# First attention of a two-layer decoder: another order of rotary, mixed values, turned keys and copies

### Which function is being tuned?

```python
h = rms_norm(layernorm(x), norm1_w)
q, k, v = heads(h @ w_qkv)
q, k = rope(rms_norm(q, q_scale)), rope(rms_norm(k, k_scale))
gamma = sigmoid(silu(h @ gg_w1) @ gg_w2)
w = softmax(where(causal, q @ k.T * 16 ** -0.5, -inf))
attn_out = w @ v                                   # goes on to w_o
q_mem = (w * 0.9 ** (i - j) * gamma[j]) @ k        # goes on to a small MLP
```

### Which lines change?

Only the order of calls changes; every instruction is the same. On TensorE the turned mix of tile k goes behind the turned keys, the turned queries and the gated keys of tile k+2. On ScalarE the copies of the masked keys and of the queries go ahead of the copy of the turned mix. On VectorE the rotary goes ahead of the mixed values' norm, the norm of x is made one tile further ahead and stands behind them, and the squares of tile 1 lose their place of their own.

```diff
--- before.py
+++ after.py
@@ -626,12 +626,12 @@
                     if k + 3 < NT:
                         gate_out(k + 3)
                         make_qkv(k + 3)
-                    if k >= 0:
-                        turn_mix(k)
                     if 0 <= k + 2 < NT:
                         turn_k(k + 2)
                         turn_q(k + 2)
                         gate_keys(k + 2)
+                    if k >= 0:
+                        turn_mix(k)
 
             @block.scalar
             def _(act):
@@ -727,11 +727,12 @@
                         gate_end(k + 3)
                     if k + 3 < NT:
                         bring_qkv(k + 3)
+                    if 0 <= k + 2 < NT:
+                        bring_k(k + 2)
+                        bring_q(k + 2)
                     if k >= 0:
                         bring_mix(k)
                     if 0 <= k + 2 < NT:
-                        bring_k(k + 2)
-                        bring_q(k + 2)
                         bring_gated(k + 2)
 
             @block.vector
@@ -816,21 +817,21 @@
                     dve.drain().then_inc(mixes, 1)
 
                 dve.wait_ge(framed, 1)
+                norm_x(0)
                 for k in range(-4, NT):
-                    if k + 4 < NT:
-                        norm_x(k + 4)
                     if 0 <= k + 1 < NT:
                         shift(k + 1)
                     if 0 <= k + 3 < NT:
                         gate_product(k + 3)
-                    if k == -2:
-                        squares(1)
+                    if 0 <= k + 2 < NT:
+                        rotary(k + 2)
                     if k >= 0:
                         norm(k)
                     if 0 <= k + 2 < NT:
                         scale_eye(k + 2)
-                        rotary(k + 2)
-                    if 0 <= k + 3 < NT and k != -2:
+                    if k + 5 < NT:
+                        norm_x(k + 5)
+                    if 0 <= k + 3 < NT:
                         squares(k + 3)
                     if k == -3:
                         for g in range(1, NG):
```

### Where does the old version spend its time?

How to read it: one execution, slowest core, us unless ns; L and a number is a source line. 1 busy time by engine, 2 the same in 40 slices (tenths; PEclk the granted TensorE clock), 3 DMA queues, 4 the chain that set the end, 5 groups by cost and what they waited for, 6 DMA issues and landing times. The chain is left out here.

```text
span 1426.2 us, 27861 instructions
## 1 busy us (share of the span) xinstructions
PE 1178.2 (83%) x10719; PEld 774.2 (54%) x10758; DVE 893.3 (63%) x1699; ACT 571.7 (40%) x1014; POOL 443.8 (31%) x423
## 2 busy tenths in 40 slices
PE   2688884779889689977999999999968979985664
PEld 1455553436556467754666666666635557762332
DVE  3466654354253257654756867856558879976886
ACT  1455554343342267642332433332212346653222
POOL 3655551233331200001223232322336631112332
PEclk9899997889999889987999999999989989995778
DMA  7100000000000203216122121222100000000000
GB/s 246 22 2 2 1 2 1 0 1 1 1 1 1 64 23 83 68 39 205 60 69 65 62 76 60 67 69 73 47 0 0 0 2 3 3 2 0 16 15 30
DMA packets 53984, 52.88 MB, mean 37 GB/s; under 512 B 27550, under 2 KB 39656, under 8 KB 53864
## 3 DMA queue, kind: packets, MB, share of 16 engines
q1 hardware_dynamic: 52728, 51.20, 11.7%
q10 hardware_dynamic: 1136, 0.03, 0.0%
HBM read 48.86 MB, written 2.36 MB: 36 GB/s over the span
## 5 line engine op out<-in xcount | busy, mean ns | idle before, releaser
L1667 POOL TENSOR_TENSOR moe_h_low<-moe_hid,moe_h_high 128x512 f16<-128x512 f32 x96 | 112.0, 1166 | 285.9 <-ACT moe_h_high L1791 285.9
L1786 ACT ACTIVATE moe_sg<-moe_slot_ps 128x512 f32<-128x512 f32 x96 | 57.2, 596 | 222.4 <-PE moe_slot_ps L1693 215.1
L1693 PE MATMUL moe_slot_ps<-moe_z_high,w_high 128*128 128x512 f16 x384 | 115.6, 383 | 0.0
L1693 PE MATMUL moe_slot_ps<-moe_z_high,w_low 128*128 128x512 f16 x384 | 115.1, 382 | 0.0
L1693 PE MATMUL moe_slot_ps<-moe_z_low,w_high 128*128 128x512 f16 x384 | 114.8, 381 | 0.0
L1863 DVE SCALAR_TENSOR_TENSOR moe_tmp<-moe_slot_ps,moe_sg 128x512 f32<-128x512 f32 x96 | 66.1, 688 | 75.4 <-PE moe_slot_ps L1693 72.9
L1701 PE MATMUL moe_out_ps<-w_high,moe_h_high 128*128 128x256 f16 (+1 forms) x384 | 105.2, 274 | 7.1 <-POOL moe_h_low L1667 7.1
L1701 PE MATMUL moe_out_ps<-w_low,moe_h_high 128*128 128x256 f16 (+1 forms) x384 | 105.3, 274 | 0.0
L1701 PE MATMUL moe_out_ps<-w_high,moe_h_low 128*128 128x256 f16 (+1 forms) x384 | 105.3, 274 | 0.0
L344 POOL TENSOR_TENSOR rr<-rr,cst 128x32 f32<-128x32 f32 x16 | 87.4, 5460 | 2.3
L1867 DVE TENSOR_TENSOR moe_hid<-moe_tmp,moe_wide_w 128x512 f32<-128x512 f32 x96 | 71.1, 741 | 24.4 <-issue 15.8
(11 more groups left out here) (347 smaller groups left out, 2982.2 us busy)
## 6 DMA issues: line engine op xcount, KB each, us to landing
moe_wide_w<-moe_shared_weights SPq DMA_DIRECT2D x64, 192.0 KB, 2.7
moe_wide_w<-moe_shared_weights SPq DMA_DIRECT2D x64, 128.0 KB, 2.9
moe_wide_w<-moe_shared_weights SPq DMA_DIRECT2D x64, 64.0 KB, 2.7
x_up_raw<-in_L_ffn_w_dram SPq DMA_DIRECT2D x16, 192.0 KB, 3.0
x_up_raw<-in_L_ffn_v_dram SPq DMA_DIRECT2D x16, 192.0 KB, 3.8
x_down_raw<-in_L_ffn_w_dram SPq DMA_DIRECT2D x8, 384.0 KB, 5.1
X<-in_x_dram SPq DMA_DIRECT2D x4, 512.0 KB, 4.9
mem<-in_L_attn_mem_w_dram SPq DMA_DIRECT2D x2, 1024.0 KB
```

The lines of the kernel that those rows point to most:

```text
L1667: pool.tensor_tensor(h_low[:, k % 2, :], hid[:, k % 2, :], h_high[:, k % 2, :], ALU.subtract).then_inc(lows, 1)
L1693: i = nc.tensor.matmul(slot_ps[:, b, x, :], ws[:, c, x, chunk_at(n)], zs[:, g % 2, c, :], start=k == 0, stop=k == 3 * C - 1)
L1786: act.activation(sg[:, k % 2, :], slot_ps[:, k % 2, 0, :], ACT.Silu, scale=1 / W_SCALE).then_inc(silu, 1)
```

### How long did it take before?

| | before |
|---|---|
| median of 3 runs | 1434.25 us (1428.79 to 1434.69) |
| profiled execution | 1428.19 us, span 1426.2 us |
| busy share of the span | TensorE 83%, VectorE 63%, ScalarE 40%, GpSimd 31% |
| starts of ScalarE's squaring (L679) in two successive tiles | 151.56 us, 163.59 us |
| TensorE busy from 156 to 168 us | 9.76 of 12.00 us, granted clock 1.00 |
| VectorE, ScalarE, GpSimd busy from 156 to 168 us | 7.48, 6.92, 7.16 us |
| granted clock from 216 to 228 us and from 228 to 240 us | 0.86, 0.77 |

### Faster or slower?

Faster: a run takes 0.67% less time than it did.

| | before | after |
|---|---|---|
| median of 14 runs | 1428.88 us (1427.2 to 1434.69) | 1420.07 us (1415.08 to 1426.94) |
| ratio | | 0.9933, 95% interval 0.9917 to 0.9949 |
| profiled execution: span | 1426.2 us | 1417.9 us |
| end of the first attention in the span | 241.94 us | 234.48 us |
| rest of the span | 1184.3 us | 1183.4 us |

The account below looks back on a forecast made before the run. A ring of handoffs between engines, none of them full, was taken to bound the steady tiles. Gains of 5.8 us (steady tiles), 3.9 us (startup) and 1.7 us (last tiles) summed to 11.4 us, giving 1423 us, range 1415 to 1429 us.

Parts of the forecast that it names:

- the steady gain: First attention, steady tiles: turning h 1.64 us instead of 2.12 us after squaring starts gives 0.48 us each, 5.8 us over twelve.
- the stretch: Steady tile, from the start of ScalarE's squaring to TensorE's turning of h: 2.12 us, to lose mix copy and normalised h.
- Startup: First tiles: rotary ahead of the squares brings first scores about 4.9 us sooner, 1.0 us given back, 3.9 us left.
- The earlier scores: Startup: first rotary ends before the second qkv product, so the first scores come about 4.9 us sooner.
- the 1.0 us allowed for: Startup: one microsecond given back, as x's fifth norm stands ahead of the third squares and waits for GpSimd's deviations.
- GpSimd's power of the norms stays hidden: First attention: the power takes 5.4 us on GpSimd and was to stay hidden within the tile of 11.5 us.
- the ring of steady tiles: GpSimd's power, its reduction and the rotary form a ring of about 10 us against a tile of 11.5 us.
- The last tiles: End of first attention: no squaring left, rotary not waiting for mixed values; less TensorE's turn of the mix, 1.7 us gained.
- The sum of the first attention: Steady tiles, startup and last tiles together: 11.4 us, all on the path because the stages run one after another.
- The foreseen 1423 us: Whole kernel's predicted time, range 1415 to 1429 us; faster by over 0.5% had chance 0.77.
- The way to a slower kernel: Mixed values behind the rotary delay turning h; each tile takes 0.5 us more; chance of slower 0.03.
- The 1438 us: Whole kernel's end time if turning h waits for TensorE and each tile takes 0.5 us more.

### Why was the prediction right, and where it wasn't?

The main cause, in each tile: before the change the copy of the turned mix stood ahead of the masked keys in ScalarE's list, and TensorE couldn't turn h before the masked keys had left the PSUM bank that both use. With only these calls of ScalarE exchanged in the kernel before, a steady tile (the distance from the squaring of one tile to that of the next in the middle of the stage) went from 12.03 to 11.54 us and the kernel to 0.9965 (0.9948 to 0.9982) of its time; with only them put back in the changed kernel, a tile took 12.03 us again and the ratio was 1.0017 (0.9995 to 1.0039). That is 0.49 us a tile. The exchange alone ended the first attention 4.6 us sooner, of the 7.5 and 8.1 us by which the whole change did in two traces (ratio 0.9933, 9.6 us).

- The size of the steady gain, 0.48 us a tile and 5.8 us over twelve tiles, was right: 0.49 us, and 132.64 - 127.23 = 5.4 us over eleven of them. It was read from the first iteration with scores of the kernel before, which had no mix copy yet: there h was turned 1.64 us after the squaring, in a steady tile 2.12 us.
- The mechanism was wrong in one half. The prediction held that two things had to leave the stretch, the mix copy and the normalised h, because the profile named h as what TensorE waits for. h never was on the path: with the norm of x put back in its old place a tile still took 11.54 us and the kernel 0.9936 of its time, and TensorE turned its h 0.11 us before VectorE began to write the next one. That h belonged to the following tile. In the kernel before, its end (165.69 us) fell by chance between the end of the masked keys (164.74 + 0.83 = 165.57 us) and the start of the turn (165.71 us), and the profile, which puts a wait for several semaphores down to the last to come, named it. The Trainium skill (Perfetto Trace Analysis, Identifying Dependency Chains) says to look at the instruction's text for the semaphores that it waits on, and that an instruction which waits on several engines may have further conditions ahead of it. The kernel's code agrees: to turn h of tile t, TensorE waits for h of tile t and for the keys of tile t-2, and the counts would have told which h was meant.
- The rotary's place does nothing for a steady tile, as the prediction implied by leaving it out of the sum there: with only the rotary put back a tile took 11.54 us. Its place shows in the startup: 16.6 us from the squaring of tile 1 to that of tile 2 with it put back, against 11.1 and 14.2 us in two traces of the changed kernel. In that run the squares of tile 1 stood ahead of the first rotary again too, so the two aren't told apart.
- Startup was mis-sized: 3.9 us foreseen, of which the first four intervals gave 53.52 - 51.26 = 2.3 us, and 1.8 us without the 0.49 us that tile 3 to 4 gains as any steady tile. The earlier scores came as foreseen (4.9 us; the interval from tile 1 to tile 2 went from 16.34 to 11.06 us), but more was given back than the 1.0 us allowed for. The step that failed is that GpSimd's power of the norms stays hidden. In the ring of steady tiles it does; in tile 2 the rotary stood 1.96 us for it. Part of that is the norm of x: VectorE stood 5.43 us for the deviations before it summed the squares that the power needs, and GpSimd stood 0.82 us for them. The rest is GpSimd's own list, which has the deviations ahead of this power: with the norm of x in its old place the rotary still stood 0.98 us.
- The earlier norm of x was not worth its place. With it put back the stretch from tile 0 to tile 4 took 49.45 us instead of 51.26 and 51.18 us, and the first attention ended at 230.99 us instead of 234.48 and 233.82 us. TensorE's clock differed between these traces, and moving the norm of tile 4 alone told nothing, so how much of this is the norm's stays open.
- The squaring of tile 0 started 1.0 and 1.2 us later in the two traces of the changed kernel. The kernel with only the mix copy put back has the same list on VectorE and started it at 25.91 us, against 25.82 us before; so the order isn't shown to cause it. The traces show where it lies: the first qkv product began at 20.0 us in all of them, and its matmuls took 4.4 us in the kernel before and 4.6 us in the one with the mix copy put back, against 5.4 and 5.7 us in the two traces of the changed kernel. The granted clock reads 1.00 over all four, so why they took longer stays open.
- The last tiles gave 0.8 and 1.6 us in the two traces instead of 1.7 us.
- The sum of the first attention is 7.5 and 8.1 us in the two traces, against 11.4 us foreseen, and the whole kernel's 9.6 us (7.3 to 11.9 us) holds both. The foreseen 1423 us was a step from a median of 1434.25 us, which lay 5.4 us above the median of 14 runs of the same kernel. That the measured 1420.07 us lies only 3 us below is in part luck: too large a gain and too high a base offset each other.
- The way to a slower kernel was that the mixed values, now behind the rotary, hold the masked keys' product and the turned mix until turning h waits for TensorE. In a steady tile it did not come: the turned mix ends at 158.68 + 0.65 = 159.33 us and the masked keys release h at 159.50 + 0.84 = 160.34 us, 1.0 us later. It did come once, in the startup of one trace: behind the rotary that had stood 1.96 us for the power, TensorE was still turning the mix when it could have turned h, and h went out 3.11 us after the squaring of tile 3 instead of 1.64 us. That interval took 13.95 us instead of 11.54 us, a part of it by the clock (the turn of the mix took 1.11 us at a granted clock of 0.50, 0.65 us in a steady tile). In the other trace of the same kernel it stayed away, as it did with the norm of x put back. The 1438 us named for this way is 3.75 us above the base, less than 0.5 us in each of twelve tiles (6 us); the difference isn't worked out there.

### What carries over to other kernels?

When an engine waits for several semaphores, work out which tile's event each one counts before taking the releaser's word: a producer that runs an iteration ahead can end at the same moment by chance. The first iterations of a software pipeline, in which some stages don't run yet, are a free experiment and gave the per-tile gain to 0.01 us. A copy that nobody waits for soon belongs behind the one that frees a shared PSUM bank. Where a change moves several calls, make each exchange alone: here one pair of ScalarE's calls gave all that a steady tile gained, and the norm of x made a tile earlier gave nothing.

### What did the runs show of the hardware?

TensorE's clock moved where the same instructions stood. In two traces of one and the same kernel the first scores took 1.10 and 1.98 us, at granted clocks of 1.00 and 0.50, and the qkv product behind them 1.98 and 3.35 us, at 1.00 and 0.57, and in a stage that no edit touched a stretch of 163 us had a granted clock of 0.98 in one kernel and of 0.95 in another, with the rest of the span 1182.8 and 1189.2 us long. Whole runs show the same: with ScalarE's two calls exchanged and nothing else, five runs at a mean granted clock of 0.915 to 0.916 took 1427.5 to 1427.8 us and seven at 0.917 to 0.922 took 1421.2 to 1423.9 us. These 6.4 us are more than the 5.4 us that eleven steady tiles gave, so a ratio alone would have misjudged the kernel with the rotary put back (0.9990); the distance from tile to tile told it to 0.01 us. The Trainium skill (TensorE: Matmul & The Clock Gate, What's actually happening) says that the clock has a lower and a full level, 1.2 and 2.4 GHz, and that the same kernel counts different numbers of slow matmuls from run to run. The traces agree: the scores take 1.10 us at the full level (granted clock 1.00) and 1.98 us at the lower one (0.50).
